# Self attention in pairs of heads: scores and values on halves of TensorE's array, probabilities normalised by two engines

**Profiler page.** How to read it: one execution, slowest core, us unless ns; L and a number is a source line. 1 busy time by engine, 2 the same in 40 slices (tenths; PEclk the granted TensorE clock), 3 DMA queues, 4 the chain that set the end, 5 groups by cost and what they waited for, 6 DMA issues and landing times. The chain is left out here.

```text
span 1526.3 us, 33234 instructions
## 1 busy us (share of the span) xinstructions
PE 1352.1 (89%) x9018; PEld 657.6 (43%) x9019; DVE 1075.1 (70%) x2028; ACT 1145.6 (75%) x4602; POOL 254.7 (17%) x283
## 2 busy tenths in 40 slices
PE   4399999999999999999999999969999999965993
PEld 3133333343333343333344333335555555553762
DVE  6298888888888878888888888876455454541223
ACT  1399999999999999999999999966545455511221
POOL 3032222222222212222222222210000000002001
PEclk9599999999999999999999999998999999876996
DMA  6954344334434433443443344314000000051112
GB/s 142 210 101 70 69 76 76 69 55 83 69 69 76 76 58 67 83 69 69 76 73 65 63 82 70 69 52 173 1 0 0 0 0 0 0 214 54 34 34 76
DMA packets 75670, 103.93 MB, mean 68 GB/s; under 512 B 9040, under 2 KB 66640, under 8 KB 73296
## 3 DMA queue, kind: packets, MB, share of 16 engines
q1 hardware_dynamic: 74832, 101.16, 32.7%
q0 software_dynamic: 768, 2.10, 0.5%
HBM read 43.72 MB, written 6.03 MB: 33 GB/s over the span
## 5 line engine op out<-in xcount | busy, mean ns | idle before, releaser
L322 ACT ACTIVATE pr<-ps,nmax 128x256 f32<-128x256 f32 x2048 | 932.9, 1252 | 52.8 <-DVE nmax L513 52.7
L322 ACT ACTIVATION_READ_ACCUMULATOR pr<-ps,nmax 128x1 f32 x2048 | 874.6, 986 | 0.0
L513 DVE TENSOR_REDUCE nmax<-ps 128x2 f32<-128x512 f32 x1024 | 690.7, 688 | 140.9 <-PE ps L356 131.8
L356 PE MATMUL ps<-q_stacked,ks 96*128 (+1 forms) x2048 | 405.4, 280 | 83.8 <-DMA ks<-kp 22.6
L356 PEld LDWEIGHTS ps<-q_stacked,ks 96*128 96x128 bf16 x2048 | 134.0, 98 | 480.8 <-ACT pr L322 352.7
L366 PE MATMUL po<-pr,vs 128*32 128x256 f32 x4096 | 323.5, 391 | 4.7 <-POOL vs L282 4.7
L282 POOL TENSOR_TENSOR vs<-v,inv 128x256 f32<-128x256 f32 x128 | 79.3, 620 | 629.1 <-DVE inv L519 608.8
L340 PE MATMUL pp<-cT,wk 128*128 128x256 f32 x512 | 162.2, 402 | 11.1 <-DMA bv<-bv_dram 9.5
L345 PE MATMUL pp<-wv,cT 128*128 128x256 f32 x512 | 154.9, 386 | 0.0
L366 PEld LDWEIGHTS po<-pr,vs 128*32 128x32 f32 x4096 | 82.7, 108 | 109.0 <-issue 93.6
L750 ACT ACTIVATE spr<-bank,snmax 128x256 f32<-128x256 f32 x128 | 59.4, 469 | 75.1 <-DVE snmax L935 75.0
(11 more groups left out here) (144 smaller groups left out, 1082.6 us busy)
## 6 DMA issues: line engine op xcount, KB each, us to landing
ks<-kp SPq DMA_DIRECT2D x384, 128.0 KB, 4.2
cT<-ctxT_dram SPq DMA_DIRECT2D x32, 512.0 KB, 3.3
fc<-fc_dram SPq DMA_DIRECT2D x8, 1024.0 KB, 12.5
pj<-pj_dram SPq DMA_DIRECT2D x8, 1024.0 KB, 11.8
q_stacked<-qp SPq DMA_DIRECT2D x12, 256.0 KB, 14.5
wqkv<-wqkv_dram SPq DMA_DIRECT2D x1, 3072.0 KB, 32.2
sorted_x<-wout SPq DMA_DIRECT2D x5, 384.0 KB, 29.2
xs<-sorted_x SPq DMA_DIRECT2D x15, 128.0 KB, 2.1
```

What stands on the lines that cost most here:

```text
L322: last = nc.scalar.activation(pr[:, par, h, :], ps[:, (2 * g + half) % SRING, i, :], ACT.Exp, bias=nmax[:, par, h:h + 1], accum_out=total[ ...
L356: mm = nc.tensor.matmul(ps[:, local % SRING, i, :], ks[:, parity, h, P * (jt % JC):P * (jt % JC + 1)], sb["q"][:, h, bass.ds(q0, T)], star ...
L513: nc.vector.tensor_reduce(nmax[:, jt % 2, 2 * hp:2 * hp + 2], ps[:, local % SRING, :, :], AX.X, ALU.max, negate=True).then_inc(max_ready, 1)
```

**Old kernel.**

| what | value |
|---|---|
| time before, median of 3 (lowest, highest) | 1528.78 us (1521.82, 1530.68) |
| profiled execution, its own time | 1528.15 us |
| span of that execution | 1526.3 us |
| first and last scores of self attention | 1053.4 and 1335.1 us from the start |
| outputs added to x, first and last of 4 sequences (L962) | 1116.2 and 1349.9 us |
| starts of three consecutive heads' scores (L807) | 1086.12, 1088.77, 1091.42 us |
| mean granted clock of TensorE, share of full | 0.949 |
| GpSimd multiply of 128x512 float32 (L273, in cross attention) | 1157 ns |
| VectorE reciprocal of a head's sums (L945) | 155 ns |

**Task.**

```python
b, n, dim = x.shape                      # 4, 256, 256
qkv = x @ w_qkv
q, k, v = jnp.split(qkv, 3, axis=-1)
q, k, v = (split_heads(q), split_heads(k), split_heads(v))
qn = q / jnp.maximum(jnp.linalg.norm(q, axis=-1, keepdims=True), EPS)
kn = k / jnp.maximum(jnp.linalg.norm(k, axis=-1, keepdims=True), EPS)
cos_dots = jnp.einsum('bhid,bhjd->bhij', qn, kn) * scale
attn = jax.nn.softmax(cos_dots, axis=-1)
out = jnp.einsum('bhij,bhjd->bhid', attn, v)
return out @ w_out + b_out
```

**Modification.** Heads go in pairs, 8 steps for 16 heads. The even head's scores use partitions 0 to 63 and the odd head's 64 to 127, alternately issued, each into a bank of its own; the values alternate between columns 0 to 63 and 64 to 127. The probabilities are normalised in place in `pr`, a ring of three pairs: even heads by GpSimd with one broadcast multiply, odd heads by VectorE. ScalarE copies the even heads' transposed tile and VectorE the odd heads'. Four projections of the next sequence, not two, are issued between the last pairs. GpSimd adds the output bias sequence by sequence.

```diff
+            with pool.Fori(0, B) as b:
+                for g in range(G):
+                    pool.wait_ge(inv_ready, HS * b + 2 * g + 1)
+                    p = pr[:, g % PAIR_RING, 0, :, :]
+                    nc.gpsimd.tensor_tensor(p, p, inv[:, 2 * g % 4, :].unsqueeze(2).to_broadcast([P, TB, T]), ALU.mult)\
+                        .then_inc(pn_even, 1)
...
+                for s in range(1, G + 2):
+                    if s <= G:
+                        exps(2 * (s - 1))
+                    if s == 1:
+                        copy_queries(4)
+                    if s >= 2:
+                        g = s - 2
+                        act.wait_ge(t_ready, HS * b + 2 * g + 1)
+                        if g >= 1:
+                            act.wait_ge(pv_done, G * b + g)
+                        nc.scalar.copy(pT[:, 0, :, :], bank[:, PT_, :].rearrange("p (j i) -> p j i", j=TB))\
+                            .then_inc(t_even, 1)
+                    if s <= G:
+                        exps(2 * (s - 1) + 1)
...
+                def scores(g):
+
+                    if g >= 2:
+                        pe.wait_ge(exp_done, HS * b + 2 * g - 2)
                     for i in range(TB):
+                        for par in range(2):
+                            r = slice(DH * par, DH * (par + 1))
+                            mm = nc.tensor.matmul(bank[:, 2 * (g % 2) + par, T * i:T * (i + 1)],
+                                                  qkT[r, g, P * i:P * (i + 1)], qkT[r, G + g, :],
+                                                  start=True, stop=True, skip_group_check=True)
+                            if i == TB - 1:
+                                mm.then_inc(s_ready, 1)
...
+                def values(g):
...
+                    for j in range(TB):
+                        for par in range(2):
+                            h = 2 * g + par
+                            mm = nc.tensor.matmul(bank[DH * par:DH * (par + 1), OUT + g % 2, 0:T],
+                                                  vv[:, j, DH * h:DH * (h + 1)], pT[:, par, j, :],
+                                                  start=(j == 0), stop=(j == TB - 1), skip_group_check=True)
+                    mm.then_inc(pv_done, 1)
...
+                for s in range(2, G + 2):
+                    turn_probabilities(2 * (s - 2))
+                    turn_probabilities(2 * (s - 2) + 1)
+                    if s < G:
                         scores(s)
+                    else:
                         with pe.If(b < B - 1):
+                            pe.wait_ge(exp_done, HS * b + 2 * s - 2)
+                            project(b + 1, 2 * (s - G))
+                            project(b + 1, 2 * (s - G) + 1)
+                    values(s - 2)
...
+                for s in range(G + 2):
+                    if s >= 3:
+                        copy_output(s - 3)
+                    if 1 <= s <= G:
+                        invert(2 * (s - 1))
...
+                    if s >= 2:
+                        g = s - 2
+                        dve.wait_ge(t_ready, HS * b + 2 * g + 2)
+                        if g >= 1:
+                            dve.wait_ge(pv_done, G * b + g)
+                        nc.vector.tensor_copy(pT[:, 1, :, :], bank[:, PT_ + 1, :].rearrange("p (j i) -> p j i", j=TB))\
+                            .then_inc(t_odd, 1)
+                    if 1 <= s <= G:
+                        invert(2 * (s - 1) + 1)
...
+                    elif s < G:
+                        maximum(2 * s)
+                        maximum(2 * s + 1)
```

More of the change, by code:

```diff
@@ L52 @@
 INNER = HS * DH
-SR = 3
-TLAG = 3
+PAIR_RING = 3
 MAX_LOG_SCALE = 4.605170185988092
@@ L645, in self_attention @@
         qkT = buf("qkT", [P, 2 * INNER // P, T])
[L646 to L650, removed]
+        nmax = buf("snmax", [P, 4, TB])
+        total = buf("stotal", [P, 4, TB])
+        inv = buf("sinv", [P, 4, TB])
+        pr = buf("spr", [P, PAIR_RING, 2, TB, T])
         pT = buf("spT", [P, 2, TB, T])
@@ L653, in self_attention @@
         bank = ctx.enter_context(nc.psum_tensor("bank", [P, 8, 512], F32))
-        QKV, QT, SC, PT_, OUT = 1, 5, 0, 3, 5
-        EARLY_BANKS, LATE_BANKS = (0, 7), (5, 6)
-        PROJ = 7
+        QT, PT_, OUT, PROJ = 5, 4, 6, 4
+        EARLY_BANKS, LATE_BANKS = (4, 7), (5, 6)
+        G = HS // 2
         logit_in, bout_in = sem("logit_in"), sem("bout_in")
@@ L673, in self_attention @@
         s_ready, max_ready, exp_done = sem("ss_ready"), sem("smax_ready"), sem("sexp_done")
-        pn_ready, t_ready, t_copied = sem("pn_ready"), sem("t_ready"), sem("t_copied")
-        normed_p = sem("normed_p")
+        inv_ready, pn_even, pn_odd = sem("sinv_ready"), sem("pn_even"), sem("pn_odd")
+        t_ready, t_even, t_odd = sem("t_ready"), sem("t_even"), sem("t_odd")
         pv_done, o_copied = sem("spv_done"), sem("o_copied")
@@ L698, in _ @@
             pool.wait_ge(ln_step, LN_ALL)
-            nc.gpsimd.tensor_tensor(sb["x"][:, :, :], sb["x"][:, :, :],
-                                    bout[:, :].unsqueeze(1).to_broadcast([P, TT, D]), ALU.add).then_inc(biased, 1)
+            with pool.Fori(0, B) as b:
[4 more added lines that the diff above has]
+                        .then_inc(pn_even, 1)
+                x = sb["x"][:, bass.ds(TB * b, TB), :]
+                nc.gpsimd.tensor_tensor(x, x, bout[:, :].unsqueeze(1).to_broadcast([P, TB, D]), ALU.add)\
+                    .then_inc(biased, 1)
         @block.scalar
@@ L718, in _ @@
                         act.wait_ge(summed, NQK * b + m - 1)
-                    nc.scalar.activation(sqr[:, m % 2, :], bank[:, QKV + m % 4, :], ACT.Square).then_inc(squared, 1)
-                    nc.scalar.copy(qk[:, t, 512 * c:512 * (c + 1)], bank[:, QKV + m % 4, :]).then_inc(qk_copied, 1)
+                    nc.scalar.activation(sqr[:, m % 2, :], bank[:, m % 4, :], ACT.Square).then_inc(squared, 1)
+                    nc.scalar.copy(qk[:, t, 512 * c:512 * (c + 1)], bank[:, m % 4, :]).then_inc(qk_copied, 1)
                 act.wait_ge(norm_step, NORM_STEPS * b + 1)
@@ L725, in _ @@
                     act.wait_ge(qkv_ready, (NQK + NV) * b + NQK + m + 1)
-                    nc.scalar.copy(vv[:, t, 512 * c:512 * (c + 1)], bank[:, QKV + (NQK + m) % 4, :])\
-                        .then_inc(vv_copied, 1)
+                    nc.scalar.copy(vv[:, t, 512 * c:512 * (c + 1)], bank[:, (NQK + m) % 4, :]).then_inc(vv_copied, 1)
                 def copy_queries(n):
@@ L733, in copy_queries, with exps @@
                                    bank[:, QT + n % 3, :].rearrange("p (a t) -> p a t", a=2)).then_inc(qt_even, 1)
+                def exps(h):
+                    g, par = divmod(h, 2)
+                    act.wait_ge(max_ready, HS * b + h + 1)
+                    if g >= PAIR_RING:
+                        act.wait_ge(t_ready, HS * b + h - 2 * PAIR_RING + 1)
+                    for i in range(TB):
+                        last = nc.scalar.activation(pr[:, g % PAIR_RING, par, i, :],
+                                                    bank[:, 2 * (g % 2) + par, T * i:T * (i + 1)],
+                                                    ACT.Exp, bias=nmax[:, h % 4, i:i + 1],
+                                                    accum_out=total[:, h % 4, i:i + 1])
+                    last.then_inc(exp_done, 1)
@@ L735, in _ @@
                 copy_queries(0)
                 copy_queries(2)
[L737 to L756, removed]
@@ new lines, in _ @@
+                for s in range(1, G + 2):
[12 more added lines that the diff above has]
+                        exps(2 * (s - 1) + 1)
+                    if s == 1:
+                        copy_queries(6)
+                    if s == G // 2:
@@ L777, in project @@
                 for k in range(KT):
-                    mm = nc.tensor.matmul(bank[:, QKV + m % 4, :], xbT[:, k, P * t:P * (t + 1)],
+                    mm = nc.tensor.matmul(bank[:, m % 4, :], xbT[:, k, P * t:P * (t + 1)],
                                           wqkv[:, k, 512 * c:512 * (c + 1)], start=(k == 0), stop=(k == KT - 1))
                 mm.then_inc(qkv_ready, 1)
-            project(0, 0)
-            project(0, 1)
+            for m in range(4):
+                project(0, m)
             pe.wait_ge(ln_step, LN_ALL)
@@ L787, in _ @@
             with pe.Fori(0, B) as b:
-                for m in range(2, NQK + NV):
+                for m in range(4, NQK + NV):
                     project(b, m)
@@ L812, in _ @@
-                for n in range(6):
+                        for par in range(2):
[5 more added lines that the diff above has]
+                                mm.then_inc(s_ready, 1)
@@ new lines, in turn_probabilities @@
+                def turn_probabilities(h):
+                    pe.wait_ge(pn_odd if h % 2 else pn_even, G * b + h // 2 + 1)
+                    if h == 0:
+                        pe.wait_ge(x_ready, b + 1)
+                    if h >= 2:
```

(88 more changed lines are left out.)

**Effect.** The kernel now needs 3.3% less time.

| | before | after |
|---|---|---|
| time, median (lowest to highest), us | 1525.63 (1521.82 to 1530.68) | 1475.13 (1474.38 to 1476.86) |
| profiled span, us | 1526.3 | 1473.6 |
| ratio, after to before | | 0.9669, 95% interval 0.9633 to 0.9704 |
| from one sequence's output to the next, average of three, us | 77.9 | 64.5 |
| first scores of self attention, from the start of the span, us | 1053.4 | 1058.7 |

The kernel became 50.5 us faster by the medians; 35 were forecast, with 1480 as the lower bound. The two spans differ by 52.7 us, and all of it lies behind the first scores, which come 5.3 us later than before. Of these 5.3 us, 1.7 arise ahead of self attention: its first transposes start at 1024.96 us, before at 1023.28.

What follows compares the result with a forecast made beforehand. TensorE bound the old kernel at 5.3 us a pair, a two-engine ring the new at about 4.15: 1.15 us less, 32 times, 37 us; fill and moved projections about cancel. Taking 35 us off gave 1494 us, 8 in 10 between 1480 and 1508.

Steps and rivals of the forecast that it cites:

- TensorE was the bound, without gaps: Self attention before the change: TensorE works without a gap, 2.65 us a head from scores to scores, 5.3 us a pair.
- the halves overlap, and TensorE needs 3.4 us a pair of heads: Scores and values: fully overlapping halves cost about 1.1 us each a pair; 4.4 us in all if halves by rows don't.
- a ring between VectorE and ScalarE sets 4.15 us a pair: Loop over pairs: maximum, exponentials, copy, odd exponentials, reciprocal and normalisation precede the next maximum, 4.1 to 4.2 us with hand-overs.
- 32 pairs at the ring's pace: All four sequences: each of 32 pairs takes about 4.15 us, 1.15 us less than before, 37 us in all.
- the fill costs 1.4 us a sequence and the moved projections give it back: Loop's ends: query copies entering the ring cost some 1.4 us a sequence; two more projections in drain gaps return about that.
- The forecast's way to a slower kernel: Shared tiles: GpSimd and VectorE slow each other and hand-overs grow; a pair takes 5.6 us, the kernel 1538 us.

**Why the prediction was right in direction and wrong in size.**

**The main cause.** The change took the kernel from 1525.6 to 1475.1 us because the two halves of TensorE's array work side by side: eight records of scores take 1.06 us where four did, eight of values 1.02. With the even and the odd head's groups separated by work that needs the other half of the array too, and all else as in the changed kernel, the kernel took 1514.9 us: 40 of the 50 us came back, though the new split of the work over three engines was still in it. The kernel before took 1528.8 us beside it and 1525.6 beside the change, so the 40 are good to a few us. With the scores alone separated it took 1494.9 us. With the even heads' normalisation back on VectorE it took 1481.0 us, 5.9 more; the odd heads' copy on VectorE was not put back alone. The page "TensorEngine Tiling (Array Packing)" of the Trainium skill, section Key Properties, says that different tiles can execute weight loads and matmuls in parallel; this case's traces agree, by rows and by columns, with the numbers above.

**The forecast that TensorE was the bound, without gaps.** Right: a head took 2.65 us from scores to scores with no wait of TensorE in it, and when the halves no longer overlapped, four records took the time of eight and 40 us came back.

**The forecast that the halves overlap, and TensorE needs 3.4 us a pair of heads.** The mechanism was right, the size too large. It measured 3.10 us (1.02 transposes, 1.06 scores, 1.02 values): the forecast had rounded both overlapped groups up to 1.1, and had not seen that the eight transposes of a pair, issued together, take 1.02 where two groups of four took 1.16. It left open whether rows overlap. They do. That is 17.6 us of TensorE's work removed in a sequence (16 x 2.65 less 8 x 3.10) and not 15.2.

**The forecast that a ring between VectorE and ScalarE sets 4.15 us a pair.** The ring runs from the even head's maxima over its exponentials, ScalarE's copy, the odd head's exponentials and VectorE's reciprocal and normalisation to the next maxima. It is there: with the next even maximum taken ahead of the odd normalisation the pace went from 3.90 to 3.23 us and the kernel to 1463.0 us. Its length was off by 0.25 us. The six durations of the forecast add up to 3.90, and it put hand-overs on top. Hand-overs from engine to engine do cost about 0.2 us, but where one instruction follows another on the same engine it starts about 0.1 us before the recorded end of the first, which gives the 0.2 back (the two multiplies last 0.62 but the maxima start 0.53 after them; the copy lasts 0.58 and the next exponential starts 0.46 after it). So a chain is summed from start to start.

**The forecast of 32 pairs at the ring's pace.** Of the loop's terms this is the one that failed most. The forecast charged all eight pairs of a sequence with the ring. In the second sequence transposes follow each other after 3.11, 3.55, 3.91, 3.90 and 3.91 us (starts at 1133.94, 1137.05, 1140.60, 1144.51, 1148.41 and 1152.32): the ring holds three full intervals, in the early ones TensorE, late from the fill, works off what the other engines have already prepared, and in the last two pairs the next sequence's projections keep TensorE busy. So TensorE stands idle 2.6 us in the loop (0.39 and three times 0.73) where 6 (8 x 0.75) had been counted. Over the four sequences it is 13.9 us (3.3, 2.6, 2.6 and 5.4, the last having no projections to issue) where 24 had been counted, 10 too many. From the start of one sequence's projections to the next the changed kernel takes 64.9 us (1105.37 to 1170.28) and the old one at full clock 77.4 (1115.85 to 1193.27): 12.5 us less, against the 8.75 of the forecast (35 over four sequences).

**What was left out: the clock.** The forecast put this term at nothing, and it is the largest single miss. The old kernel's profiled run lost 6.3 and 5.4 us in two stretches in which TensorE was granted half its clock; without them its span would be about 1514.6 us (1526.3 less 11.7), and its fastest of 13 later runs took 1514.93 us, with the highest mean clock of them, 0.960. The changed kernel had such stretches too (its granted clock was 0.79 between 1128 and 1136 us), and eight transposes took 1.92 us there and not 1.09, eight scores 1.90 and not 1.14. Yet that sequence took only 0.85 us longer from the first scores to the output projection than the first one, which ran at full clock (40.44 against 39.59), since TensorE had idle time to lose. So of the 50.5 us about 40 are the change's own and about 10 are the old kernel's half-clock stretches that no longer show in the time. That split is read from traces; no run held the clock fixed.

**How the terms add up.** The 12.5 us hold for the second and the third sequence alone. The first gives 4.2 (9.5 from the first scores to the output projection, less the 5.3 by which these scores come later), the fourth 10.7, and 1.1 lie behind self attention: 41.0 us, with the old kernel's two stretches taken out, where 35 were forecast. So the errors in the loop's terms partly cancel against costs that the forecast did not have, and the larger part of the 17.7 us by which the spans' difference exceeds the forecast is the clock's 11.7.

**The forecast that the fill costs 1.4 us a sequence and the moved projections give it back.** Neither was run alone. In the second sequence TensorE waits 4.1 us before its first transposes of probabilities (1.73 and 2.37) where the old kernel waited 2.2 (0.37, 0.73, 0.67 and 0.45), so the fill costs 1.9 us. The drain gives back only the 0.52 us that the old kernel waited before the output projection, as it had no other gap there. A further cost that the prediction did not have falls once: of the 5.3 us by which the first scores come later (1058.7 against 1053.4), 3.7 arise in self attention, as TensorE issues four projections ahead of the second half's transposes (at 1035.2 us, before at 1030.1) and then waits 3.27 us for ScalarE.

**The forecast's way to a slower kernel: GpSimd and VectorE slowing each other on shared tiles.** No sign of it in the pace: GpSimd's multiply took 1.04 us beside VectorE's copy out of PSUM, less than the 1.2 forecast, and with the even normalisation on VectorE in its place the pace stayed 3.90 us. The multiply ended 0.3 us before VectorE's own normalisation began (1147.81 against 1148.13 us), so in these steps the two multiplies on the shared tile never met.

**What to carry to other kernels.**

Matmuls that use half of the array's rows or columns took half their time when a group of one half was followed directly by a group of the other. With four records to a half it made no difference whether they alternated (1475.18 against 1475.13 us), but a group of four full-array transposes between the halves took the overlap away (four scores in 1.06 us again). When a bound falls, write down the next ring from start to start, and ask in how many steps of the loop it will hold: fill and drain may be half of a short loop. A kernel bound without gaps by TensorE also pays for each half-clock stretch (6.3 and 5.4 us in the kernel before, 0.85 us in the changed one's second sequence), so slack bought there can be worth more than a full-clock trace says.

**What the runs showed of the hardware.**

The order within a run of records on both halves is not the order of execution. With four records of the even half issued ahead of four of the odd one, two records had started within 0.09 us, where four records of one half alone had started one in 0.08 us, and the group of eight lasted 1.14 us as when alternated. The record that reports the even head's scores as done is the fourth issued, and it started in the last of four pairs, 0.75 us after the first.

The mean granted clock goes with the scatter of a kernel that TensorE binds. The kernel with the halves kept apart by other work, bound by TensorE again, fell into two groups: six runs from 1511.6 to 1515.3 us with a mean granted clock of 0.953 to 0.958, and four from 1525.7 to 1527.1 us with 0.946 to 0.949. The changed kernel's four runs lie within 2.5 us (1474.4 to 1476.9) with a mean clock from 0.948 to 0.953.

VectorE's multiplies last longer beside GpSimd's addition of the bias. When it overlaps the odd normalisation (1.27 us from 1090.67), the two multiplies that last 0.61 us elsewhere take 1.32. VectorE's timeline of the changed kernel:

```profile
1087.13 0.61 DVE L966 TENSOR_SCALAR spr<-spr,sinv 128x256 f32<-128x256 f32 x2
...
1091.03 1.32 DVE L966 TENSOR_SCALAR spr<-spr,sinv 128x256 f32<-128x256 f32 x2
```

It happens once in each of the four sequences, in the last pair, with 1.32 us each time. No kernel without the overlap was run, so that the addition is the cause is argued from these four, and what it costs is open.
